# A branch hint at the head of every loop of a six-stage language-model kernel

## Chip, cores, metric

One core of a Trainium2 chip. The number that counts is the device time of one execution, in microseconds (us).

## What is computed

One block of a language model on 2 sequences of 2048 tokens, width 256, all in float32:

```python
x = tok_emb[tokens] + pos_emb[...]
for l in range(4):                       # token mixer
    x_in, x_gate = split(x @ W_in.T)     # 2 x 512 wide
    u = silu(conv4(x_in) + cb)
    hs = scan(0.95*h + 0.05*(u @ WB.T))
    y = (hs @ WC.T + Dv*u) * silu(x_gate)
    x = layernorm(y @ Wo.T + x)
h = x + attention(layernorm(x))          # 16 heads of 64, k and v from a latent of 128, causal
h = h + experts(layernorm(h))            # 8 experts; each takes the 512 tokens that score highest for it
```

## The kernel before

The program is written per engine: each of PE, DVE, ACT, POOL and SP has its own instruction stream, and they meet only at semaphores. There are six stages, one after the other, each with a loop around a long, unrolled body. "Iterations" counts the passes of that loop; most stages also have unrolled work ahead of it and behind it.

| stage | loop lines | iterations | roughly from, to (us) |
|---|---|---|---|
| token mixer | L191 | 2 | 0 to 938 |
| latent | L710, L726, L758, L771, L796 | 2 | 938 to 980 |
| attention | L991 (SP: L1021) | 7 | 1026 to 3106 |
| router | L1464 (SP: L1474, POOL: L1504) | 3 (SP and POOL: 4) | 3110 to 3328 |
| choice of tokens | L1893 (DVE), L1937 (PE) | 4 | 3396 to 3448 |
| experts | L2032 (SP: L2040, POOL: L2094) | 3 (SP: 4) | 3450 to 3635 |

In the token mixer one iteration is a block of 512 tokens through 8 units (4 layers, 2 sequences). In attention one iteration is a pair of heads: four jobs (2 heads, 2 sequences), numbered 0 to 3. A job has 40 steps. In a step PE computes a tile of scores (`at_ps_s`, L1264 and L1266) that runs 4 steps ahead, ACT takes its exponential (`at_e`, L1167), POOL rounds it (`at_e_hi`, L1079), DVE makes the remainder (`at_e_lo`, L1244), and PE multiplies both parts with the values (L1279, L1280, L1281; L1281 is the last matmul of a step, so 40 of them are one job). Woven between are the row maxima of the next job (L1341 on PE, L1225 on DVE) and, in jobs 1 and 3, the projections of the job after. Jobs 0 and 2 hold the same work. The loop closes behind job 3; after the seventh pass four more jobs follow, unrolled, and they belong to the last pair of heads.

On every engine a loop is a body, an addition to the loop's register, and a compare-and-branch that goes back to the head while iterations are left. The first instruction of a pass is a register instruction with the loop's line (the profile calls it FUSED_REGOPS; the order of instructions calls it ISA). A "back edge" below is a compare-and-branch that is taken; an "exit" is one that isn't.

Of the kernel before, what the change touches and what calls it, by code (L numbers as in the profile page):

```python
# [35 lines left out]
def build_token_mixer(nc, d, h_out):  # L36
# [23 lines left out]
    ROUNDS = T // BLK  # L60
# [13 lines left out]
    with ExitStack() as ctx:  # L74
# [112 lines left out]
        def run(eng, unit, finish):  # L187

            for u in range(UNITS):
                unit(0, u, True, False)  # L190
            with eng.Fori(1, ROUNDS - 1) as rnd:  # L191
                for u in range(UNITS):
                    unit(rnd, u, False, False)
            for u in range(UNITS):
                unit(ROUNDS - 1, u, False, True)
            finish(ROUNDS, -1)
# [467 lines left out]
def build_latent(nc, d, rows_in, x_t, c_t):  # L664
# [5 lines left out]
    GROUPS = TOKENS // GRP  # L670
    PAR, BANKS = 4, 2
    with ExitStack() as ctx:
# [34 lines left out]
        @block.sync  # L707
        def _(sp):
            sp.dma_start(w_down[:], d["w_kv_down"].rearrange("(k p) r -> p k r", p=P)).then_inc(w_down_in, 16)
            with sp.Fori(0, GROUPS // PAR) as rnd:  # L710
                for i in range(PAR):
                    g = rnd * PAR + i

                    sp.wait_ge(z_ready.sem, z_ready.done(g - PAR))
                    sp.dma_start(rows[i][:], rows_in[bass.ds(g * GRP, GRP), :]
                                 .rearrange("(t p) n -> p t n", p=P)).then_inc(rows_in_sem[i], 16)

        @block.gpsimd
        def _(pool):
            pool.sem_inc(rstd_ready.sem, rstd_ready.start)  # L720
            pool.memset(minus_half[:], -0.5).then_inc(ident_zero, 1)
            pool.memset(ident[:], 0.0).then_inc(ident_zero, 1)
            pool.wait_ge(ident_zero, 2)
            pool.affine_select(out=ident[:], in_=ident[:], compare_op=ALU.not_equal, fill=1.0, base=0,
                               pattern=[[-1, P]], channel_multiplier=1).then_inc(set_up, 1)
            with pool.Fori(0, GROUPS // PAR) as rnd:  # L726
                for i in range(PAR):
                    g = rnd * PAR + i
                    pool.wait_ge(stat_step.sem, stat_step.done(g))
                    pool.tensor_tensor(rstd[i][:], var_eps[i][:], minus_half[:],  # L730
                                       ALU.pow).then_inc(rstd_ready.sem, 1)

        @block.vector
        def _(dve):
# [22 lines left out]

            with dve.Fori(0, GROUPS // PAR) as rnd:  # L758
                for i in range(PAR):
                    row_stats(rnd * PAR + i, i, (rnd + 1) * 16)  # L760
                    if i % 2 == 1:
                        normalise(rnd * PAR + i - 1, i - 1)
                        normalise(rnd * PAR + i, i)

        @block.tensor
        def _(pe):
# [3 lines left out]
            pe.wait_ge(w_down_in, 16)  # L770
            with pe.Fori(0, GROUPS // PAR) as rnd:  # L771
                for i in range(PAR):
# [20 lines left out]
        def _(act):  # L793
            act.sem_inc(x_ready.sem, x_ready.start)
            act.sem_inc(c_ready.sem, c_ready.start)
            with act.Fori(0, GROUPS // PAR) as rnd:  # L796
                for i in range(PAR):
# [13 lines left out]
def build_attention(nc, d, x_t, c_t, o_t, sums):  # L811
# [38 lines left out]
    with ExitStack() as ctx:  # L850
# [133 lines left out]
        def run(eng, job):  # L984

            job(-1, HEADS_PER_ROUND - 1, -1, True, False)  # L990
            with eng.Fori(0, PAIRS - 1) as rnd:  # L991
                for hh in range(HEADS_PER_ROUND):
                    job(rnd * HEADS_PER_ROUND + hh, hh, rnd, True, True)
            for hh in range(HEADS_PER_ROUND):
                more = hh < HEADS_PER_ROUND - 1
                job((PAIRS - 1) * HEADS_PER_ROUND + hh, hh, PAIRS - 1, more, True)

        @block.sync
        def _(sp):
# [20 lines left out]
            load_v(0)  # L1020
            with sp.Fori(0, PAIRS - 1) as rnd:  # L1021
                for hh in range(HEADS_PER_ROUND):
# [345 lines left out]
def build_router(nc, d, o_t, sums, h_in, h_rows, x_rows, probs):  # L1368
# [21 lines left out]
    with ExitStack() as ctx:  # L1390
# [66 lines left out]
        def run(eng, turn):  # L1457
# [5 lines left out]
            turn(0, 0, 0, True, True, False)  # L1463
            with eng.Fori(0, ROUNDS) as rnd:  # L1464
                turn(rnd * PAR + 1, 1, rnd, True, True, True)
                turn(rnd * PAR + 2, 0, rnd + 1, True, True, True)
# [4 lines left out]
        def _(sp):  # L1471
            for s in stored:
                sp.sem_inc(s, STORED)
            with sp.Fori(0, GROUPS // PAR) as rnd:  # L1474
                for i in range(PAR):
# [13 lines left out]
        def _(pool):  # L1489
# [9 lines left out]
            for n, first in enumerate((0, LO)):  # L1499
# [3 lines left out]
                                   channel_multiplier=1).then_inc(set_up, 1)  # L1503
            with pool.Fori(0, GROUPS // PAR) as rnd:  # L1504
                for i in range(PAR):
# [202 lines left out]
def build_choice(nc, probs, n_chosen, slot_ids, slot_gates):  # L1708
# [18 lines left out]
    with ExitStack() as ctx:  # L1727
# [81 lines left out]
        def _(dve):  # L1809
# [82 lines left out]
            dve.sem_inc(hot_ready.sem, hot_ready.start)  # L1892
            with dve.Fori(0, E // 2) as rnd:  # L1893
                for i in range(2):
# [23 lines left out]
        def _(pe):  # L1918
# [17 lines left out]
            pe.sem_inc(placed.sem, placed.start)  # L1936
            with pe.Fori(0, E // 2) as rnd:  # L1937
                for i in range(2):
# [10 lines left out]
def build_experts(nc, d, x_rows, slot_ids, slot_gates, out):  # L1949
# [11 lines left out]
    with ExitStack() as ctx:  # L1961
# [68 lines left out]
        def run(eng, step):  # L2030

            with eng.Fori(0, E // 2 - 1) as rnd:  # L2032
                for i in range(2):
                    step(rnd * 2 + i, i, rnd, True)
# [4 lines left out]
        def _(sp):  # L2039
            with sp.Fori(0, E // 2) as rnd:  # L2040
                for i in range(2):
# [12 lines left out]
        def _(pool):  # L2054
# [38 lines left out]
            gather(1, 1)  # L2093
            with pool.Fori(0, E // 2 - 1) as rnd:  # L2094
                for i in range(2):
# [239 lines left out]
```

## Time and profile before

| | |
|---|---|
| time, median of 3 runs | 3640.78 us (3639.35 to 3646.89) |
| span of the profiled execution | 3635.0 us |
| what a run's median has beyond that span | 5.8 us (3640.78 less 3635.0; the profiled execution has no time of its own beside its span) |
| PE busy | 3213.2 us, 88% of the span |
| DVE, POOL, ACT busy | 79%, 52%, 46% |
| mean granted TensorE clock | 0.951 |

The span is the time from the first to the last instruction. Busy time counts work in an engine's datapath; register, branch and semaphore instructions are not in it, so a stall of an engine's instruction stream shows as idle time.

### The profile page before, as it was taken

What the parts mean: (1) busy time and instruction counts of PE and PEld (TensorE: products, weight loads), DVE (VectorE), ACT (ScalarE), POOL (GpSimd) and SP (SyncE); (2) the same over time, 40 slices, a digit from 0 to 9 for tenths busy, and PEclk for the clock granted to TensorE, in tenths of its full rate; (3) what the DMA queues carried; (4) which work ended last, traced back from release to release, by engine and by line L of the source; (5) the groups of instructions that cost most, each with busy time, mean ns of one, the idle gap of its engine ahead of it and who ended that gap; (6) DMA issues with size and microseconds to landing.
All of it is one profiled execution on the core that took longest, in us unless ns stands there. A gap on an engine that the chain in (4) does not pass through costs nothing. (4 is left out here: it accounts for less than half of the span.)

```text
span 3635.0 us, 60300 instructions
## 1 busy us (share of the span) xinstructions
PE 3213.2 (88%) x15538; PEld 2267.8 (62%) x15538; DVE 2857.0 (79%) x5139; ACT 1659.6 (46%) x3015; POOL 1880.8 (52%) x2359
## 2 busy tenths in 40 slices
PE   6898999999589999999999999999999999785487
PEld 4666766666366666666666666666666666464376
DVE  6988888988588778878878778788778888565754
ACT  4444444444245545555555555545555555100054
POOL 3546455544345656656656566556566667201044
PEclk9999999999899999999999999999999999897589
DMA  3000000000100000000000000000000000441044
GB/s 119 21 7 24 1 25 6 12 1 1 62 6 13 10 10 12 9 12 11 9 12 12 9 11 11 11 9 11 11 11 11 10 8 12 148 152 41 8 136 99
DMA packets 66735, 100.28 MB, mean 28 GB/s; under 512 B 12112, under 2 KB 44112, under 8 KB 66128
## 3 DMA queue, kind: packets, MB, share of 16 engines
q1 hardware_dynamic: 48208, 74.11, 6.7%
q0 software_dynamic: 7680, 12.59, 1.7%
q10 hardware_dynamic: 10496, 9.51, 0.8%
q8 instruction: 146, 2.39, 0.3%
q14 instruction: 205, 1.68, 0.2%
HBM read 62.37 MB, written 33.82 MB: 26 GB/s over the span
## 5 line engine op out<-in xcount | busy, mean ns | idle before, releaser
L1079 POOL TENSOR_SCALAR at_e_hi<-at_e 128x512 fp32r<-128x512 f32 (+3 forms) x1280 | 827.7, 652 | 713.7 <-ACT at_e L1167 560.4
L1167 ACT ACTIVATE at_e<-at_ps_s 128x512 f32<-128x512 f32 (+3 forms) x1280 | 672.8, 530 | 639.3 <-PE at_ps_s L1266 325.1
L1225 DVE TENSOR_REDUCE at_part_max<-at_ps_max 128x1 f32<-128x512 f32 (+3 forms) x1280 | 754.1, 602 | 156.6 <-PE at_ps_max L1344 83.5
L1244 DVE TENSOR_TENSOR at_e_lo<-at_e,at_e_hi 128x512 fp32r<-128x512 f32 (+3 forms) x1024 | 719.0, 709 | 47.5 <-POOL at_e_hi L1079 42.5
L1341 PE MATMUL at_ps_max<-at_k_hh,at_q_hl 128*128 128x512 f32 (+3 forms) x1280 | 536.7, 434 | 70.7 <-DVE at_part_max L1225 48.6
L1279 PE MATMUL at_ps_o<-at_e_hi,at_v_hi 128*66 128x512 f32 (+3 forms) x1280 | 497.8, 389 | 11.8 <-DVE at_e_lo L1244 10.2
L1264 PE MATMUL at_ps_s<-at_q_hl,at_k_hh 128*128 128x512 f32 (+3 forms) x1280 | 481.3, 376 | 27.6 <-issue 22.1
L1266 PE MATMUL at_ps_s<-at_q_hm,at_k_lo 128*128 128x512 f32 (+3 forms) x1280 | 474.6, 371 | 0.0
L1281 PE MATMUL at_ps_o<-at_e_hi,at_v_lo 128*66 128x512 f32 (+3 forms) x1280 | 468.0, 366 | 0.0
L1280 PE MATMUL at_ps_o<-at_e_lo,at_v_hi 128*66 128x512 f32 (+3 forms) x1280 | 466.9, 365 | 0.0
L1068 POOL TENSOR_TENSOR at_e_lo<-at_e,at_e_hi 128x512 fp32r<-128x512 f32 (+2 forms) x256 | 335.3, 1310 | 47.2 <-POOL at_e_hi L1079 38.0
L428 DVE SCALAR_TENSOR_TENSOR tm_u<-tm_xin,tm_conv_w,tm_u 128x512 f32<-128x512 f32 x384 | 318.3, 849 | 44.8 <-ACT tm_xin L329 35.6
L1341 PEld LDWEIGHTS at_ps_max<-at_k_hh,at_q_hl 128*128 128x128 f32 x1280 | 250.4, 197 | 163.5 <-DVE at_part_max L1225 75.2
L1264 PEld LDWEIGHTS at_ps_s<-at_q_hl,at_k_hh 128*128 128x128 f32 x1280 | 246.8, 193 | 133.0 <-issue 26.0
L1266 PEld LDWEIGHTS at_ps_s<-at_q_hm,at_k_lo 128*128 128x128 f32 x1280 | 246.6, 193 | 39.5
L577 PE MATMUL tm_ring_a<-tm_x_hi,tm_w_in_hi 128*128 128x512 f32 x512 | 220.9, 431 | 45.5 <-DVE tm_x_lo L490 26.0
L609 PE MATMUL tm_ring_d<-tm_w_out,tm_u 128*128 128x256 f32 x1024 | 232.4, 384 | 7.8 <-POOL tm_u L307 7.6
L1281 PEld LDWEIGHTS at_ps_o<-at_e_hi,at_v_lo 128*66 128x66 f32 x1280 | 177.8, 139 | 91.9 <-issue 2.6
L1280 PEld LDWEIGHTS at_ps_o<-at_e_lo,at_v_hi 128*66 128x66 f32 x1280 | 179.7, 140 | 72.8 <-issue 10.5
L609 PEld LDWEIGHTS tm_ring_d<-tm_w_out,tm_u 128*128 128x128 f32 x1024 | 195.3, 192 | 40.6 <-POOL tm_u L307 9.8
L1279 PEld LDWEIGHTS at_ps_o<-at_e_hi,at_v_hi 128*66 128x66 f32 x1280 | 184.7, 144 | 52.4 <-DVE at_e_lo L1244 25.8
L282 POOL TENSOR_TENSOR tm_rstd<-tm_var_eps,tm_minus_half 128x4 f32<-128x4 f32 x32 | 33.6, 1050 | 336.7 <-DVE tm_var_eps L467 336.6
(262 smaller groups left out, 5856.8 us busy)
## 6 DMA issues: line engine op xcount, KB each, us to landing
attention_t<-at_o_sb SPq DMA_DIRECT2D x128, 128.0 KB
ro_o_slab<-attention_t SPq DMA_DIRECT2D x8, 2048.0 KB, 11.1
ex_w_up<-in_w_up SPq DMA_DIRECT2D x8, 768.0 KB, 4.1
ex_w_dn<-in_w_dn SPq DMA_DIRECT2D x8, 768.0 KB, 6.0
tm_done<-in_w_in SPq DMA_DIRECT2D x8, 512.0 KB, 5.1
h_mixed<-tm_done SPq DMA_DIRECT2D x8, 512.0 KB, 2.8
la_rows<-h_mixed SPq DMA_DIRECT2D x8, 512.0 KB, 4.5
ro_rows<-h_mixed SPq DMA_DIRECT2D x8, 512.0 KB, 5.3
```

The lines of the kernel that those rows point to most:

```text
L609: mm = pe.matmul(ring_d[n % D_RING][:, j, :], y[:, c, t * P:(t + 1) * P], w_out[:, l, c, :], start=(c == 0), stop=(c == IC - 1))
L1068: pool.tensor_tensor(e_lo[sn % E_RING][:, off:], e[sn % E_RING][:, off:], e_hi[sn % E_RING][:, off:].bitcast(F32), ALU.subtract).then_inc( ...
L1079: pool.tensor_scalar(e_hi[sn % E_RING][:, off:], e[sn % E_RING][:, off:], 1.0, 1.0, ALU.mult, ALU.mult).then_inc(e_rounded.sem, 1)
L1167: act.activation(e[sn % E_RING][:, off:], ps_s[sn % S_RING][:, off:], ACT.Exp, scale=SCALE).then_inc(e_ready.sem, 1)
L1225: dve.tensor_reduce(part_max[:, i, u:u + 1], ps_max[n % MAX_RING][:, 0:w], AX.X, ALU.max).then_inc(max_read.sem, 1)
L1244: dve.tensor_tensor(e_lo[sn % E_RING][:, off:], e[sn % E_RING][:, off:], e_hi[sn % E_RING][:, off:].bitcast(F32), ALU.subtract).then_inc(e ...
L1264: pe.matmul(out[:, off:], k_hh[h][:, keys], q_hl[h][:, queries], start=True, stop=False)
L1266: mm = pe.matmul(out[:, off:], k_lo[h][:, keys], q_hm[h][:, queries], start=False, stop=not diagonal)
L1279: pe.matmul(out[:, off:], v_hi[b][:, kc, h, :], e_hi[i][:, off:], start=(kc == 0), stop=False)
L1280: pe.matmul(out[:, off:], v_hi[b][:, kc, h, :], e_lo[i][:, off:], start=False, stop=False)
L1281: pe.matmul(out[:, off:], v_lo[b][:, kc, h, :], e_hi[i][:, off:], start=False, stop=(s in ENDS)).then_inc(pv_done.sem, 1)
L1341: mm = pe.matmul(out[:, 0:w], q_hl[hn][:, i * P:(i + 1) * P], k_hh[hn][:, u * QB:u * QB + w], start=True, stop=not diagonal)
```

## The change

Every loop, on every engine that runs it, gets one new instruction: a branch hint, the first instruction of each pass, which names the loop's own closing branch and says that it is likely taken. 16 lines of the source change, all in the way of these; 27 hints are added (6 on PE, 6 on DVE, 5 each on ACT, POOL and SP). Nothing else is added, removed or moved.

```diff
@@ build_token_mixer, run()
-            with eng.Fori(1, ROUNDS - 1) as rnd:
+            with nc.Fori(1, ROUNDS - 1, engines=(eng.engine,), hint_back_edge=True) as rnd:
...
@@ build_latent, DVE
-            with dve.Fori(0, GROUPS // PAR) as rnd:
+            with nc.Fori(0, GROUPS // PAR, engines=(dve.engine,), hint_back_edge=True) as rnd:
...
@@ build_attention, run()
-            with eng.Fori(0, PAIRS - 1) as rnd:
+            with nc.Fori(0, PAIRS - 1, engines=(eng.engine,), hint_back_edge=True) as rnd:
...
@@ build_attention, SP
-            with sp.Fori(0, PAIRS - 1) as rnd:
+            with nc.Fori(0, PAIRS - 1, engines=(sp.engine,), hint_back_edge=True) as rnd:
...
```

PE, at the head of the attention loop (`at_ps_m` and `at_ps_s` are its accumulators in PSUM); a + marks what the change adds, between the branch into the loop and the first register instruction of a pass:

```order
 L1355 MATMUL at_ps_m<-at_ident_r,at_minus_max 66x128 x4
 L991 UNCONDITIONAL_BRANCH
+L991 BRANCH_PREFETCH_HINT
 L991 ISA
 L1259 ISA
```

The hint is the only new row; the closing branch stands 1684 rows further down, unchanged.

DVE, at the head of the same loop (`at_e_lo` is the remainder of the exponentials):

```order
 L1244 TENSOR_TENSOR at_e_lo<-at_e,at_e_hi 128x256
 L991 UNCONDITIONAL_BRANCH
+L991 BRANCH_PREFETCH_HINT
 L991 ISA
 L1209 ISA
```

Again one row, and its closing branch is 714 rows further down.

## Rows read from the trace of the kernel before

**Rows 1.** Page, span and busy times of the engines

```profile
span 3635.0 us, 60300 instructions
PE 3213.2 (88%) x15538; PEld 2267.8 (62%) x15538; DVE 2857.0 (79%) x5139; ACT 1659.6 (46%) x3015; POOL 1880.8 (52%) x2359
```

**Rows 2.** Instructions of line 991, 1552 to 1557 us: ns (min/median/max), start; q: sequencer

```profile
L991 PEldq COMPARE_BRANCH  x1: 4165/4165/4165, 1552.3 to 1552.3; - x1
...
L991 ACTq COMPARE_BRANCH  x1: 45/45/45, 1553.1 to 1553.1; - x1
L991 DVEq COMPARE_BRANCH  x1: 63/63/63, 1553.1 to 1553.1; - x1
...
L991 POOLq COMPARE_BRANCH  x1: 45/45/45, 1553.9 to 1553.9; - x1
L991 ACTq FUSED_REGOPS  x1: 68/68/68, 1555.9 to 1555.9; - x1
L991 DVEq FUSED_REGOPS  x1: 85/85/85, 1556.1 to 1556.1; - x1
L991 PEldq FUSED_REGOPS  x1: 68/68/68, 1556.6 to 1556.6; - x1
L991 POOLq FUSED_REGOPS  x1: 68/68/68, 1556.7 to 1556.7; - x1
```

**Rows 3.** Instructions of line 2032, 3495 to 3510 us

```profile
L2032 PEldq COMPARE_BRANCH  x1: 207/207/207, 3503.2 to 3503.2; - x1
L2032 PEldq FUSED_REGOPS  x1: 68/68/68, 3503.4 to 3503.4; - x1
```

**Rows 4.** DMA queues, 1552.33 to 1817.7 us: packets, MB, share of 16 engines

```profile
q8 instruction: 14, 0.23, 0.4%
q14 instruction: 23, 0.19, 0.2%
```

**Rows 5.** DMA queues, 3503.1 to 3579.3 us (whole answer on queues)

```profile
q0 software_dynamic: 3108, 4.32, 31.1%
q1 hardware_dynamic: 2304, 6.83, 25.9%
```

**Rows 6.** Waits of PE, 1285 to 2875 us: us in total, times, longest

```profile
PE at_ps_s L1264 <- issue: 21.9, 6, 4.1
```

**Rows 7.** Timeline of PE, 1551 to 1562 us: start, us, instruction

```profile
1557.00 0.79 PE L1264 MATMUL at_ps_s<-at_q_hl,at_k_hh 128*128 128x512 f32 x1 [4.14 <-issue]
1557.59 0.63 PE L1266 MATMUL at_ps_s<-at_q_hm,at_k_lo 128*128 128x512 f32 x1
...
1561.27 0.40 PE L1266 MATMUL at_ps_s<-at_q_hm,at_k_lo 128*128 128x512 f32 x1
```

**Rows 8.** Windows of L1281, first six job 0: us, busy, PEclk, DMA share, GB/s

```profile
1552.88:1623.14 70.26, 15.13 (x40) 5.75 (x40) 0.93 0.04 10
...
sum 413.16, PE 90.60 PEld 34.30; mean PE 15.10 PEld 5.72
```

**Rows 9.** The same windows for the six job 2 that follow

```profile
sum 388.06, PE 88.17 PEld 33.81; mean PE 14.69 PEld 5.63
```

**Rows 10.** The same for job 0 behind the loop's exit

```profile
2873.59:2938.01 64.42, 14.75 (x40) 5.64 (x40) 0.97 0.04 10
```

**Rows 11.** Instructions of line 191, 466 to 476 us

```profile
L191 PEldq COMPARE_BRANCH  x1: 3473/3473/3473, 469.0 to 469.0; - x1
```

**Rows 12.** Windows of L609: the mixer unit with the back edge, and its like

```profile
457.07:487.98 30.91, 7.07 (x32) 6.07 (x32) 0.89 0.06 20
679.61:707.48 27.87, 7.60 (x32) 5.91 (x32) 1.00 0.06 20
```

**Rows 13.** Instructions of line 991, 2872 to 2879 us: the exit

```profile
L991 PEldq COMPARE_BRANCH  x1: 76/76/76, 2873.0 to 2873.0; - x1
```

**Rows 14.** DMA queues, 1806.8 to 1818.4 us

```profile
DMA packets 0, 0.00 MB, mean 0 GB/s; under 512 B 0, under 2 KB 0, under 8 KB 0
```

**Rows 15.** DMA queues, 2873 to 2892 us

```profile
q8 instruction: 1, 0.02, 0.3%
```

More of the change, by code:

```diff
@@ L709, in _ @@
             sp.dma_start(w_down[:], d["w_kv_down"].rearrange("(k p) r -> p k r", p=P)).then_inc(w_down_in, 16)
-            with sp.Fori(0, GROUPS // PAR) as rnd:
+            with nc.Fori(0, GROUPS // PAR, engines=(sp.engine,), hint_back_edge=True) as rnd:
                 for i in range(PAR):
@@ L725, in _ @@
                                pattern=[[-1, P]], channel_multiplier=1).then_inc(set_up, 1)
-            with pool.Fori(0, GROUPS // PAR) as rnd:
+            with nc.Fori(0, GROUPS // PAR, engines=(pool.engine,), hint_back_edge=True) as rnd:
                 for i in range(PAR):
@@ L770, in _ @@
             pe.wait_ge(w_down_in, 16)
-            with pe.Fori(0, GROUPS // PAR) as rnd:
+            with nc.Fori(0, GROUPS // PAR, engines=(pe.engine,), hint_back_edge=True) as rnd:
                 for i in range(PAR):
@@ L795, in _ @@
             act.sem_inc(c_ready.sem, c_ready.start)
-            with act.Fori(0, GROUPS // PAR) as rnd:
+            with nc.Fori(0, GROUPS // PAR, engines=(act.engine,), hint_back_edge=True) as rnd:
                 for i in range(PAR):
@@ L1463, in run @@
             turn(0, 0, 0, True, True, False)
-            with eng.Fori(0, ROUNDS) as rnd:
+            with nc.Fori(0, ROUNDS, engines=(eng.engine,), hint_back_edge=True) as rnd:
                 turn(rnd * PAR + 1, 1, rnd, True, True, True)
@@ L1473, in _ @@
                 sp.sem_inc(s, STORED)
-            with sp.Fori(0, GROUPS // PAR) as rnd:
+            with nc.Fori(0, GROUPS // PAR, engines=(sp.engine,), hint_back_edge=True) as rnd:
                 for i in range(PAR):
@@ L1503, in _ @@
                                    channel_multiplier=1).then_inc(set_up, 1)
-            with pool.Fori(0, GROUPS // PAR) as rnd:
+            with nc.Fori(0, GROUPS // PAR, engines=(pool.engine,), hint_back_edge=True) as rnd:
                 for i in range(PAR):
@@ L1892, in _ @@
             dve.sem_inc(hot_ready.sem, hot_ready.start)
-            with dve.Fori(0, E // 2) as rnd:
+            with nc.Fori(0, E // 2, engines=(dve.engine,), hint_back_edge=True) as rnd:
                 for i in range(2):
@@ L1936, in _ @@
             pe.sem_inc(placed.sem, placed.start)
-            with pe.Fori(0, E // 2) as rnd:
+            with nc.Fori(0, E // 2, engines=(pe.engine,), hint_back_edge=True) as rnd:
                 for i in range(2):
@@ L2030, in run @@
         def run(eng, step):
-            with eng.Fori(0, E // 2 - 1) as rnd:
+            with nc.Fori(0, E // 2 - 1, engines=(eng.engine,), hint_back_edge=True) as rnd:
                 for i in range(2):
@@ L2039, in _ @@
         def _(sp):
-            with sp.Fori(0, E // 2) as rnd:
+            with nc.Fori(0, E // 2, engines=(sp.engine,), hint_back_edge=True) as rnd:
                 for i in range(2):
@@ L2093, in _ @@
             gather(1, 1)
-            with pool.Fori(0, E // 2 - 1) as rnd:
+            with nc.Fori(0, E // 2 - 1, engines=(pool.engine,), hint_back_edge=True) as rnd:
                 for i in range(2):
```

## The prediction

> **What bounds the kernel now.** The page comes first: PE is busy for 88% of a span of 3635.0 us, DVE for 79% [rows 1]. So PE sets the pace, and what the change can touch is time in which PE has nothing to do. The change is to branches, so the instructions of the loops' own lines come next. In the attention loop PE's taken back edge at 1552.3 us lasts 4165 ns, and the first instruction of the next pass starts at 1556.6. On the other three engines the branch is recorded as short, but they are just as late: DVE branches at 1553.1 and goes on at 1556.1, ACT from 1553.1 to 1555.9, POOL from 1553.9 to 1556.7 [rows 2]. The register instruction that is late waits for no semaphore. The short expert loop shows what a back edge costs otherwise: 207 ns, and the next pass begins 0.2 us after its branch [rows 3].
>
> The DMA queues say what the long ones wait for. One pass of attention has 14 packets of 16 KB on q8 and 23 of 8 KB on q14, both of the kind "instruction" [rows 4]: the bodies don't stay in the engines and are read again in every pass. From 3503.1 to 3579.3 us, in which PE takes two back edges of the expert loop or leaves it, there is no row of that kind [rows 5]. So a back edge is cheap where the head is still in the engine, and costs some 3 to 4 us where it must be read, because the read starts only when the branch has been taken.
>
> What this does to PE is the row of its waits: from the first to the last back edge of attention, L1264 waits 21.9 us in 6 waits that nothing but "issue" ends, the longest 4.1 [rows 6]. The timeline has one of them: 4.14 us ahead of the matmul at 1557.00. The next matmul of 512 columns takes 0.63 us, and a like one at 1561.27 takes 0.40 [rows 7]: behind the pause PE runs at the lower of its two clock levels (1.2 GHz, against 2.4) for some microseconds.
>
> **The change, part by part.** First, what a full success is worth. The jobs measure it without a model. Six job 0 (those behind a back edge) take 413.16 us together, the first of those shown 70.26 [rows 8]. Six job 2 of the same passes, with the same work and no back edge, take 388.06 [rows 9]. The difference is 25.1 us, 4.2 per back edge: 21.9 of pause [rows 6], and 3.2 of slow clock. The check on it is the job 0 that is unrolled behind the exit: 64.42 us [rows 10], and a job 2 is 388.06 / 6 = 64.7. So job 0 loses nothing but the back edge, and PE, which sets the pace, would gain all of it.
>
> Second, the mixer. Its loop has one back edge, and PE's branch there lasts 3473 ns [rows 11]. The unit it falls into takes 30.91 us, its like in the next round 27.87 [rows 12]: 3.0 us. Here the same holds for the pause and the clock together. The other four loops have back edges like the expert loop's [rows 3], and nothing to gain. Together 25.1 + 3.0 = 28.1 us.
>
> Third, what is left of a back edge. A hinted one shouldn't be cheaper than one whose head is there: 0.2 us in [rows 3], against 76 ns of a branch not taken [rows 13]. Seven of them leave 7 x 0.13 = 0.9 us.
>
> Fourth, the hint itself. The trace has no such instruction. Its nearest rows are the register instruction at the head, 68 to 85 ns [rows 2], and the taken branch of 207 ns [rows 3]. PE executes 21 hints (2 + 2 + 7 + 3 + 4 + 3 passes): between nothing, as PE's instruction stream runs ahead of its matmuls (PE's branch at 1552.3 stands ahead of matmuls that end at about 1552.9, where the first window of [rows 8] begins), and 21 x 0.207 = 4.3 us. I take 0.2 us: it lies nearest to the register instruction (21 x 0.07 = 1.5), nearly all of it under queued matmuls. If that cover were gone it would be the 1.5.
>
> Fifth, is there time to read the head early? For the engines with 8 KB packets yes: from 1806.8 to 1818.4 us, the 11.6 us up to a back edge, nothing at all is read [rows 14]. The queues are empty, and a read that takes 3 us when it is late would lie there unseen.
>
> Sixth, the exits. The hint says "taken" in the last pass too, and is wrong there. If the head is read in place of the code behind the loop, that code must be read late. Now the exit costs PE 76 ns [rows 13], and between 2873 and 2892 us only one 16 KB packet comes in [rows 15], so PE works for microseconds from code it already has. The cost is between nothing, if reading goes on in sequence once the branch has been decided, and one full pause (4.2) for each exit. I take nothing: the remaining code in hand is the cover. If it is gone, see the rivals.
>
> Sum: 28.1 - 0.9 - 0.2 = 27.0 us off. Against the profiled span that is 3608.0; runs have 5.8 us more at the median, so **3613.8 us**.
>
> The Trainium skill, "Runtime: NRT & Kernel Launch", section "Instruction fetch mechanics", says that a taken branch whose target isn't among the pages held forces a read of it before execution can go on; the trace agrees, with 4165 ns against 207. The same section says of the instruction memory "Prefetch is purely sequential". By that sentence a hint could change nothing and the time would be 3640.8, the first rival below.
>
> **The rivals.** *The hint does nothing* (chance 0.14). What the rows show is only that reads now come late at back edges [rows 2]; nothing in the trace shows that the reading can be steered. The body is long (1684 rows on PE from hint to branch), and the hint may be forgotten by its end. Time 3640.8. Against it: the queues stand idle before the branch [rows 14], so only the knowledge is missing, and the hint carries it.
>
> *Right at back edges, wrong at exits* (0.17). Each wrong exit costs a pause like a back edge. For the two long loops that is 4.2 + 3.0 = 7.2 us, time 3621.0. If all six stages pay it, 7.2 + 4 x 4.2 = 24.0, time 3637.8. For it: the code behind the exit must be read at some time. Against it: it isn't needed at once [rows 15], and the short loops read nothing in their passes [rows 5].
>
> *Some engines only* (0.10). If the others still stop, the wait moves to them. ACT is back at 1555.9 and PE at 1556.6 [rows 2], PE's score banks are drained by ACT, and PE gets no further than about two steps ahead. A step is 64.7 / 40 = 1.6 us. If PE alone is freed, it gains about 0.7 us and part of a step, some 1.5 of 4.2 per back edge: 7 x 1.5 = 10 us, time 3631. PE would then wait for `at_e`, and the timeline would name ACT in place of "issue".
>
> *Slower: the hint spoils the sequential reading* (0.09). The hint stands at the head of the body, thousands of instructions ahead of its branch. If the reader goes for the target as soon as it is told, the block that comes next isn't there when PE arrives, once per pass, and the head that was read early is overwritten before it is used. The back edges then stay as they are and each pass gains a second pause of 28.1 / 7 = 4.0 us. Place: one block behind the head. In the two long loops there are 9 passes: +36 us, time 3677. It is slower by more than can be told from two such pauses on (8 us), as nothing is won against them. For it: nothing but the distance; against it: a hint that names a branch by its place can be kept until that place comes up.
>
> **How the numbers follow.** The forecast (back edges hidden, exits free) has 0.50; its own range is 3612 to 3618, from the whole 28.1 kept (3612.7) to hints at their upper bound (28.1 - 0.9 - 4.3 = 22.9 kept, 3617.9). The exit rival reaches to 3637.8, the partial one lies at 3631. Up to there it is 0.77; to leave out no more than 0.2 the range must touch the case of no effect at 3640.8. Below, I allow for 5 us more than the sum, since DVE's and POOL's own pauses may show in waits that job 2 does not price. So 3608 to 3641. A difference of 0.2% (7.3 us) is about the least that a measurement of this kernel can tell from no change: faster by more 0.75 (0.50 + 0.10 + 0.15 of the exit rival), within 0.16 (0.14 + the rest of the exit rival), slower 0.09.
>
> **What the profile after would show.** If right: PE's back edges at L991 at 0.2 to 0.3 us in place of up to 4.2, no "issue" wait of L1264 above 0.5, six job 0 at 64.7 to 65.0 us each, granted clock in them 0.97, as in [rows 10], in place of 0.93 [rows 8]; the number of instruction packets per pass hardly changed, but one 16 KB packet on q8 ahead of the branch and none begun behind it. The unit of the mixer at 27.9. At the exit at L991 a branch as short as now, and no pause in the 20 us behind it. If the exits pay, there is one "issue" wait of 3 to 4 us on PE within a block behind 2873 less what was won. If the hint does nothing, all of [rows 2] stays. If it spoils the reading, a pause of 3 to 4 us stands behind each head. The prediction fails if reads can't be steered, or if a wrong hint at an exit costs more than the one pause I allow it as a rival.

## The result and the profile after

The changed kernel takes 3632.23 us (median of 8 runs, 3627.27 to 3638.35), the kernel before in runs on the same chip 3642.53 (8 runs, 3638.98 to 3647.16). The ratio is 0.9973 with a 95% interval of 0.9963 to 0.9983: about 10 us faster where 27 were forecast. The time lies inside the range of 3608 to 3641; the forecast of 3613.8 was missed by 18 us.

The page of the changed kernel, to be read against [rows 1]:

```profile
span 3625.4 us, 60396 instructions
PE 3212.8 (89%) x15538; PEld 2264.3 (62%) x15538; DVE 2862.7 (79%) x5139; ACT 1661.1 (46%) x3015; POOL 1876.2 (52%) x2359
```

The span is 9.6 us shorter, with the same work in it. Now the hint itself: instructions of line 991 in the changed kernel, 1545 to 1556 us (columns as in [rows 2]):

```profile
L991 PEldq COMPARE_BRANCH  x1: 342/342/342, 1550.7 to 1550.7; - x1
L991 PEldq BRANCH_PREFETCH_HINT  x1: 36/36/36, 1551.1 to 1551.1; - x1
...
L991 DVEq COMPARE_BRANCH  x1: 68/68/68, 1551.5 to 1551.5; - x1
...
L991 DVEq FUSED_REGOPS  x1: 85/85/85, 1552.1 to 1552.1; - x1
```

PE's back edge took 4165 ns in [rows 2] and takes 342; DVE is back 0.6 us behind its branch, not 3.0. The hint costs 36 ns. PE's other five back edges of attention take 349 or 350 ns, and the mixer's takes 477. The instruction queues show how. First the changed kernel in the 17.7 us behind its branch (1550.7 to 1568.4), then the kernel before in the same stretch behind its own (1552.3 to 1570):

```profile
q8 instruction: 2, 0.03, 0.7%
q14 instruction: 3, 0.02, 0.4%
```

```profile
q8 instruction: 3, 0.05, 1.3%
q14 instruction: 6, 0.05, 0.9%
```

One 16 KB packet and three 8 KB packets fewer: one per engine. In the 20.7 us ahead of the branch both kernels have 1 and 2 packets. So the number read ahead hasn't grown; I take it that the last one read there is now the head of the body, where it used to be the code behind the loop. (The trace names no addresses, so that last point is inferred.) The prediction's sign for it, one 16 KB packet ahead of the branch and none begun behind it, came only by half: two still begin behind the branch.

The waits of PE from the first to the last back edge of attention (1285 to 2862 us; us in total, times, longest), to be read against [rows 6]:

```profile
PE at_ps_max L1341 <- DVE at_k_lo L1213: 18.4, 12, 1.9
PE at_ps_o L1279 <- DVE at_e_lo L1244: 14.4, 28, 1.1
```

The 21.9 us at L1264 are gone (what is left of that row is 1.3 us in 3 waits, the longest 0.4). But in the kernel before these two rows, over the same passes, read

```profile
PE at_ps_max L1341 <- DVE at_k_lo L1213: 12.2, 8, 1.9
...
PE at_ps_o L1279 <- DVE at_e_lo L1244: 6.3, 12, 0.9
```

so 14.3 us of waiting for DVE have come in. The timeline of PE at the first hinted back edge shows the order of events; to be read against [rows 7]:

```profile
1289.65 0.49 PE L1264 MATMUL at_ps_s<-at_q_hl,at_k_hh 128*128 128x512 f32 x1 [0.42 <-issue]
...
1292.78 0.32 PE L1341 MATMUL at_ps_max<-at_k_hh,at_q_hl 128*128 128x128 f32 x1 [1.23 <-DVE at_k_lo L1213]
```

The pause is 0.42 us, not 4.14, and the matmuls right behind it are not at the lower clock; 3 us later PE waits 1.23 us for DVE.

The windows of L1281 for job 0 (columns as in [rows 8]), first and third of six and the sum:

```profile
1289.25:1354.74 65.49, 14.66 (x40) 5.56 (x40) 0.97 0.04 10
...
1812.25:1878.91 66.66, 14.88 (x40) 5.65 (x40) 0.95 0.04 10
...
sum 394.73, PE 88.18 PEld 33.51; mean PE 14.70 PEld 5.58
```

and for job 2, against [rows 9]:

```profile
1944.19:2008.85 64.66, 14.65 (x40) 5.66 (x40) 0.97 0.05 13
2204.92:2271.47 66.55, 14.87 (x40) 5.64 (x40) 0.95 0.05 12
...
sum 393.00, PE 88.40 PEld 33.86; mean PE 14.73 PEld 5.64
```

Job 0 has lost 18.4 us (413.16 to 394.73), not 25.1, and job 2, which the change doesn't touch, has become 4.9 us longer (388.06 to 393.00). The odd jobs stay at 783.2 and 783.5 together. Attention gives 13.3 us. That is one pair of profiles. Over all profiles here, the six passes take 1584.5 to 1588.3 us in the six whose PE has no hint there (before, e2, e3, e7, e12, e16), and 1571.0 to 1573.8 in seven with hints on all engines (the changed kernel, e1, e5, e11, e13, e14, e15), so the gain is 10.7 to 17.3 us by the pair.

Where do two job 2 with the same instructions differ by 1.9 us? Windows of all of PE's work (us, PE busy, PEclk, DMA share, GB/s), each job cut at +12 and +30 us. The short one:

```profile
1944.19:1956.19 12.00, 10.03 (x48) 0.86 0.16 40
1956.19:1974.19 18.00, 15.83 (x87) 1.00 0.04 9
```

and the long one:

```profile
2204.92:2216.92 12.00, 9.30 (x50) 1.00 0.16 41
2216.92:2234.92 18.00, 15.71 (x75) 0.81 0.04 9
```

Each has a stretch at the lower clock level. In the short job it falls into the first 12 us (clock 0.86), where PE waits for DVE in any case: 48 matmuls against 50 are done, nearly the same. In the long job it falls into the stretch behind (0.81), where PE has work without a pause: 75 matmuls against 87, and the job ends 1.9 us later. It is also longer there: 0.81 over 18 us is 3.4 us less of full clock, 0.86 over 12 is 1.7. A hinted job 0 has it there too, shorter; the one of 65.55 us that begins at 2074.09:

```profile
2074.09:2086.09 12.00, 9.04 (x48) 1.00 0.11 27
2086.09:2104.09 18.00, 16.28 (x81) 0.91 0.04 9
```

So of the 1.9 us some 0.9 come from where the stretch lies (65.55 against 64.66) and 1.0 from its double length. All twelve even jobs of the changed kernel fit: the three with the stretch in the first 12 us take 64.66 to 64.75, the six with 0.91 behind that 65.49 to 65.82, the three with 0.81 there 66.55 to 66.66. In the kernel before, all six job 2 have it in the first 12 us; the one that begins at 1688.39:

```profile
1688.39:1700.39 12.00, 10.04 (x48) 0.86 0.16 40
1700.39:1718.39 18.00, 15.86 (x87) 1.00 0.04 10
```

Five of its six job 0 had two: one right behind the pause, and a second behind the first 12 us, here in the one of [rows 8]:

```profile
1564.88:1582.88 18.00, 15.67 (x72) 0.81 0.07 17
```

The sixth, the shortest (67.60), had none behind the first 12 us. The hint takes away the pause and the first of the two; a stretch behind the first 12 us stays.

The mixer: windows of L609 in the changed kernel, the unit with the back edge and then two units of the third round, against the 30.91 of [rows 12]:

```profile
456.95:484.91 27.96, 7.07 (x32) 6.08 (x32) 0.94 0.06 21
732.68:761.47 28.79, 7.07 (x32) 6.08 (x32) 0.94 0.00 1
761.47:790.06 28.59, 7.07 (x32) 6.08 (x32) 1.00 0.01 2
```

and those two units of the third round in the kernel before:

```profile
735.49:762.69 27.20, 7.07 (x32) 6.08 (x32) 1.00 0.00 1
762.69:790.12 27.43, 7.07 (x32) 6.08 (x32) 1.00 0.00 1
```

3.0 us are won at the back edge, as forecast, and 2.8 lost again in the third round (28.79 + 28.59 against 27.20 + 27.43). The waits of DVE from 704 to 780 us in the changed kernel have a row that the kernel before doesn't have:

```profile
DVE tm_mean_var L465 <- issue: 2.5, 1, 2.5
```

DVE stops for 2.5 us, about 75 us behind the loop's exit, while an 8 KB instruction packet comes in. PE then waits 1.95 us for `tm_z_hat`. The stop ends at 766.4, so it lies in the second of the two units. The first is longer too, at a granted clock of 0.94, and that isn't the stop's doing: in e1 below, where the mixer has no hint and DVE no stop, the same two units take

```profile
735.29:764.10 28.81, 7.07 (x32) 6.08 (x32) 0.94 0.00 1
764.10:790.88 26.78, 7.07 (x32) 6.08 (x32) 1.00 0.01 1
```

and e3, e4, e7 and e9 have the like. Against them the stop costs 1.8 us (28.59 against 26.78); the other 1.0 of the 2.8 is where the lower clock fell.

Last the router: windows of L1620 (its last matmul of a group of tokens; seven of eight groups). The kernel before, fourth and sum:

```profile
3199.71:3223.74 24.03, 15.53 (x65) 1.00 0.44 154
...
sum 169.86, PE 114.78; mean PE 16.40
```

and the changed one:

```profile
3187.43:3213.65 26.22, 17.73 (x65) 0.87 0.40 141
...
sum 171.20, PE 116.37; mean PE 16.62
```

A group takes 24.0 to 24.3 us or 25.0 to 26.3, and the longer ones have the lower granted clock; the changed kernel has more of them. With the first group and the work up to the experts' first product (`ex_ps_m`) the stretch is 366.2 us in place of 362.5: 3.7 lost.

The account of this pair of profiles (another pair, e11 and e12 below, differs by 11.9 us in place of 9.6): attention -13.3, mixer's last three rounds +0.6 (-3.0 at the back edge, +2.8 in the two units of the third round, +0.8 in other units), router +3.7, all else -0.6; together -9.6. In the other pair attention gives 16.1, the mixer 0.4, and the router takes 4.7.

### The profile page after: what moved, and what is told of

Read it like the earlier page. It is cut to its first block and busy times, and to the rows that moved or that the text cites. A ratio compares the mean times of both kernels' runs of the same rounds, so it can differ in the third digit from the quotient of the medians.

```text
span 3625.4 us, 60396 instructions
## 1 busy us (share of the span) xinstructions
PE 3212.8 (89%) x15538; PEld 2264.3 (62%) x15538; DVE 2862.7 (79%) x5139; ACT 1661.1 (46%) x3015; POOL 1876.2 (52%) x2359
## 5 line engine op out<-in xcount | busy, mean ns | idle before, releaser
L1244 DVE TENSOR_TENSOR at_e_lo<-at_e,at_e_hi 128x512 fp32r<-128x512 f32 (+3 forms) x1024 | 730.4, 720 | 51.7 <-POOL at_e_hi L1079 48.3
L1264 PE MATMUL at_ps_s<-at_q_hl,at_k_hh 128*128 128x512 f32 (+3 forms) x1280 | 476.8, 372 | 7.3 <-ACT at_e L1167 4.2
L1281 PE MATMUL at_ps_o<-at_e_hi,at_v_lo 128*66 128x512 f32 (+3 forms) x1280 | 465.8, 364 | 0.0
L1264 PEld LDWEIGHTS at_ps_s<-at_q_hl,at_k_hh 128*128 128x128 f32 x1280 | 244.7, 191 | 109.4 <-ACT at_e L1167 14.3
L609 PE MATMUL tm_ring_d<-tm_w_out,tm_u 128*128 128x256 f32 x1024 | 232.6, 384 | 7.8 <-POOL tm_u L307 7.6
L1281 PEld LDWEIGHTS at_ps_o<-at_e_hi,at_v_lo 128*66 128x66 f32 x1280 | 177.2, 138 | 92.2 <-issue 3.1
L1280 PEld LDWEIGHTS at_ps_o<-at_e_lo,at_v_hi 128*66 128x66 f32 x1280 | 179.5, 140 | 71.9 <-issue 10.7
L609 PEld LDWEIGHTS tm_ring_d<-tm_w_out,tm_u 128*128 128x128 f32 x1024 | 195.2, 192 | 41.0 <-POOL tm_u L307 10.2
L307 POOL TENSOR_TENSOR tm_u<-tm_u,tm_gate 128x512 f32<-128x512 f32 x128 | 190.3, 1516 | 35.6 <-DVE tm_u L501 35.6
```

The source lines that it names most:

```text
L609: mm = pe.matmul(ring_d[n % D_RING][:, j, :], y[:, c, t * P:(t + 1) * P], w_out[:, l, c, :], start=(c == 0), stop=(c == IC - 1))
L1244: dve.tensor_tensor(e_lo[sn % E_RING][:, off:], e[sn % E_RING][:, off:], e_hi[sn % E_RING][:, off:].bitcast(F32), ALU.subtract).then_inc(e ...
L1264: pe.matmul(out[:, off:], k_hh[h][:, keys], q_hl[h][:, queries], start=True, stop=False)
L1280: pe.matmul(out[:, off:], v_hi[b][:, kc, h, :], e_lo[i][:, off:], start=False, stop=False)
L1281: pe.matmul(out[:, off:], v_lo[b][:, kc, h, :], e_hi[i][:, off:], start=False, stop=(s in ENDS)).then_inc(pv_done.sem, 1)
```

## The experiments

All ratios are to the kernel before, from runs on the same chip, with 95% intervals. "Attention loop" is the stretch of the six passes from the first back edge to the exit: 1584.5 us before, 1571.2 in the changed kernel.

**Each part alone.** Hints in attention only (L991, L1021), in the mixer only (L191), and in the four short stages only:

```diff
 # e1: hint_back_edge=True at L991 and L1021, False elsewhere
 # e2: True at L191 alone
 # e3: True everywhere but L191, L991 and L1021
+            with nc.Fori(0, PAIRS - 1, engines=(eng.engine,), hint_back_edge=True) as rnd:
```

> Hints in the attention loop alone (all five engines). My own sum (every pause at a back edge won, nothing given back) says 25 us off, near 3617. The theory of the clock says: the six pauses go, but spells at the lower clock level now fall on work in some jobs, so only 12 to 16 us come off (3627 to 3630), and single jobs 2 of a pass are 1 to 2 us longer than 64.7 while jobs 0 are near 65.6. The theory of wrong exits says the attention part is won whole and what is missing in the full change is lost at exits elsewhere: 21 to 25 us off.

> Hints in the token mixer's loop alone. My own sum says 3.0 us off (3639.5). The theory of wrong exits says nothing comes off (within 1 us of before): the unit with the back edge falls from 30.9 to 27.9 us, and DVE stands still for 2.6 us some 75 us behind the exit, as it must read a block late. The theory of the clock alone would have no stop of DVE there, only a spell at the lower clock level in one of the units of the last round, if it happens to fall there again.

> Hints in the four short loops alone (latent, router, choice, experts). The theory that a hint in a loop whose head is held anyway costs nothing but its own 0.04 us gives no change (3640 to 3643). The theory that the short loops pay for what the full change lost after attention gives 3 to 4 us more than before.

Measured: attention 3629.35, 0.9965 [0.9952, 0.9979], 13 us faster; mixer 3644.64, 1.0008 [0.9999, 1.0017]; short stages 3644.04, 1.0005 [0.9996, 1.0015]. In e1 job 0 sums to 394.7 and job 2 to 395.5 us, four of the six at 66.5 to 66.6. In e2 the unit with the back edge is 27.93 us and the two units behind the exit 57.33, with the same stop of 2.5 us on DVE: won and lost again. So the whole gain is attention's, and the mixer's hints are worth nothing that can be measured as they stand. The 3.0 us of the mixer's back edge are one pair as well: without a hint there the unit takes 30.1 to 31.6 us in the profiles, and the mixer's last three rounds 659.2 to 662.2; e2 has 662.0.

**The exit.** The same hint in the two long loops, but its target is decided by a register that says whether this is the last pass, so that it is right at the exit too. No other loop has a hint:

```diff
+        nc.regs_alu(last, registers, end - 1, op=ALU.is_ge)
+        reg = last[eng.engine] if hasattr(last, "__getitem__") else last
+        loc = eng.mark_branch_hint_location(reg)
...
+        eng.br_lt(registers, end, on_true=f"{name}_loop", on_false=f"{name}_end").branch_hint(loc)
```

> Hints in the two long loops, on all engines, but each pass tells whether it is the last (a register says taken or not taken), so the hint is right at the exit too; one more register instruction per pass. The theory of wrong exits says that DVE's 2.6 us stop in the mixer's last round is gone, and that this kernel is some 2 to 3 us faster than the one with hints in attention alone (near 0.9958 of before, 3627). The theory that exits are free says the mixer gives its 3 us in both forms and nothing changes against the full change (0.9973).

Measured: 3628.76, 0.9955 [0.9942, 0.9968]. DVE's stop behind the mixer is gone (0.2 us in place of 2.5 in its row), and the three windows of the mixer are

```profile
458.51:486.31 27.80, 7.55 (x32) 5.91 (x32) 1.00 0.06 21
735.18:762.39 27.21, 7.07 (x32) 6.08 (x32) 1.00 0.00 1
762.39:789.93 27.54, 7.07 (x32) 6.07 (x32) 1.00 0.00 1
```

27.80 at the back edge, and 54.75 for the other two. This shows that the wrong direction at the exit made the stop: all six profiles with the mixer's plain hint have it, and no other has. The last three rounds take 658.55 us, 0.6 less than the best and 3.6 less than the worst of the unhinted ones. In the time of the whole kernel e5 can't be told from e1 or from e13 below (their intervals overlap).

Attention's exit was not free of it, but it was cheap. In the changed kernel PE, 7 us behind its exit, has a row that the kernel before lacks (waits of PE, 2860 to 2890 us):

```profile
PE at_ps_max L1341 <- issue: 1.4, 1, 1.4
```

A 16 KB instruction packet lands 1.5 us before that wait ends. The job behind the exit takes 64.33 us even so, 64.42 in [rows 10]. In e1 it is POOL that stops there, for 2.6 us until 20 us behind PE's exit, and in e13 ACT, for 2.1 us until 49 us behind it; e5 has none of them. The prediction's sign "no pause in the 20 us behind it" did not come.

**Which engines.** Attention's hints on PE alone, and on all but PE:

```diff
+            with nc.Fori(0, PAIRS - 1, engines=(eng.engine,), hint_back_edge=eng.engine == PE_ENGINE) as rnd:   # e6
+            with nc.Fori(0, PAIRS - 1, engines=(eng.engine,), hint_back_edge=eng.engine != PE_ENGINE) as rnd:   # e7
```

> A hint on PE alone, in the attention loop alone. PE's branch falls from 4 us to 0.35; the other four still read late. If PE's own pause is all that binds, as much comes off as with all hints (13 us). If the other three engines' pauses bind as well, PE waits for at_e (ACT) or at_e_lo (DVE) some 2 us instead, jobs 0 are 67 to 68.5 us, and 3 to 7 us come off.

> Hints in the attention loop on DVE, ACT, POOL and SP, not on PE. PE sets the pace, and its branch still lasts 3.3 to 4.2 us: nothing comes off (3640 to 3643), jobs 0 at 67.6 to 70.3. If the others' lateness behind the back edge was part of what a job 0 costs, it comes down to some 67 us and up to 6 us come off.

Measured: PE alone 3633.85, 0.9976 [0.9967, 0.9984]; the others alone 3642.21, 0.9998 [0.9990, 1.0007]. The timeline of PE in e6 (its lines are one further down), behind a pause of only 0.51 us, shows who binds then:

```profile
1295.60 0.47 PE L1342 MATMUL at_ps_max<-at_k_hh,at_q_hl 128*128 128x128 f32 x1 [3.64 <-DVE at_k_lo L1214]
```

PE waits 3.64 us for `at_k_lo`, since DVE still reads its head late (it is back 3.3 us behind its branch). Job 0 sums to 405.7 us in e6 and 414.3 in e7: 7.4 of the 18.4 come from PE's hint alone, nothing from the others' alone, the rest only from both. In e6 job 2 sums to 392.3, 4.2 more than before. (The prediction named ACT as the engine PE would wait for; it is DVE.) The instruction queues follow the hints: in the 17.7 us behind PE's branch e6 has 2 packets on q8 and 6 on q14, e7 has 3 and 3, so q8 is PE's and q14 that of DVE, ACT and POOL.

**Are early pauses free?** After these runs I held that a pause at the start of a job costs nothing, as it only moves the stretch at the lower clock to where PE waits anyway. The test is 20 counts on an unused semaphore on PE at the start of jobs 0 and 2, with attention's hints:

```diff
+                if runs and more and h == 0:
+                    for _ in range(20):
+                        pe.sem_inc(paused, 1)
```

> Hints in the attention loop (as the run with hints in attention alone), and on PE 20 increments of a semaphore nobody waits for at the start of job 0 and job 2: some 2 us in which PE issues nothing, just ahead of its own wait for at_k_lo (1.2 to 1.9 us). The theory of the clock: in jobs without such a pause the spell at the lower level comes 14 us into the job and costs 0.9 to 1.9 us; with a pause at the start it comes 4 to 5 us into the job, where PE waits anyway. So all jobs 2 are 64.7 to 65.3 and none 66.6, jobs 0 at most 65.5, and the whole is not slower than with hints alone (3625 to 3630), though 14 pauses were added. Without that theory 14 pauses of 1 to 2 us cost 10 to 25 us (3640 to 3655).

Measured: 3683.17, 1.0107 [1.0089, 1.0125], slower by 39 us. The row of waits, 1285 to 2900 us:

```profile
PE at_ps_s L1265 <- issue: 56.8, 12, 7.4
```

and PE's first back edge of attention (the lines are one further down; instructions of line 992, 1294 to 1302 us):

```profile
L992 PEldq COMPARE_BRANCH  x1: 3302/3302/3302, 1295.0 to 1295.0; - x1
```

The twelve waits are of two kinds. The six at job 2 are 2.6 to 2.7 us: the 20 counts follow each other every 0.15 us, 3.0 us in all, as meant. The six at job 0 are 5.9 to 7.4, and there the counts are only a part. PE's hint stands at the head (it is recorded, 40 ns), but the back edge is as slow as without it: the six take 2.8 to 4.1 us, where the unhinted ones of [rows 2] and its like take 3.3 to 4.2, and three 16 KB packets come in behind the first of them, as in the kernel before. DVE, ACT and POOL, with the same hints, are back within 0.6 us. So at job 0 this run doesn't test the theory. At job 2 it does: all six are 67.0 to 67.2 us, where 64.7 to 65.3 was expected, so of a pause of 2.6 us there 2.4 are paid, and the theory in that form falls. (Job 0 sums to 432.2 and job 2 to 402.7.) What the placing of the lower clock costs isn't measured by this run.

Why the hint failed on PE is open. Two things differ from e1, where the same hint works: the counts stand right behind it, and PE's body is 40 rows longer. The other engines' streams are as in e1. No run takes the two apart.

**Written out.** No loop, so no back edge and no hint: attention alone, attention and mixer, and all stages. (`Fori` becomes Python's `range`. SP's own loop in attention, L1021, stays in the first two.)

```diff
-            with eng.Fori(0, PAIRS - 1) as rnd:
+            for rnd in range(PAIRS - 1):
```

> The attention loop written out seven times: no back edge, no exit and no hint there, all else as before. My own sum says 25 us off (3617), all jobs 0 at 64.7. The theory of the clock says no more than 14 to 20 us come off, since spells at the lower level still fall on work, although no branch is left in the stage; jobs 0 at 64.4 to 64.8 where no long spell falls on them. The theory that a hinted back edge still costs some 0.9 us each would show as 5 to 6 us more won here than in the run with hints in attention alone.

> Both long loops written out, mixer and attention: no back edge, no exit, no hint in them. The run with attention written out gave 0.991. The mixer's pause was measured as 3.0 us, so 3 us more should come off (0.990, 3605.5), plus a microsecond or two for addresses that need no register arithmetic. If the mixer gains nothing even so, its 3 us go into something else than a wrong exit (the clock).

> Every loop of the program written out, the four short ones too. Their back edges cost 0.2 to 0.3 us each and their heads are held, so 1 to 3 us more should come off than with the two long loops written out (0.9889): 0.988 to 0.9885. If reading code that was held before costs something, it is no faster than that run.

Measured: 3608.90, 0.9910 [0.9895, 0.9925]; 3602.57, 0.9889 [0.9875, 0.9903]; 3596.00, 0.9864 [0.9846, 0.9881], 49 us faster than before and the fastest of all. In e4 the sums are 388.77 us for job 0 and 389.67 for job 2: here job 0 is at last worth as much as job 2, 24.4 us less than in [rows 8]. So the 25 us I had priced are in the program; the hints take a bit over half of them. The odd jobs are 4.4 us shorter as well (778.8), which no back edge explains. The page of e10 and its instruction queues:

```profile
span 3594.7 us, 47584 instructions
...
q8 instruction: 125, 2.05, 0.2%
q14 instruction: 122, 1.00, 0.1%
```

It has 12,700 fewer instructions to execute than before (14,391 register instructions fewer, as addresses are constants, and 2,133 more that only wait or count), and it reads fewer instruction packets than the loops do (146 and 205 before, 141 and 188 in the changed kernel): a body that doesn't stay in the engine is read in every pass anyway. Code read straight on shows no stop of the kind seen at back edges. How much of the 49 us is the missing register instructions and how much the missing back edges, no run separates.

**The same kernels again.** No edit:

> The changed kernel once more, for a second profile. The theory of the clock says that the sum of the six jobs 0 is the same as in the first (394.7), that DVE's stop of 2.6 us in the mixer's last round is there again, and that some jobs 2 are again 66.6 us and others 64.7, but not the same ones. If the lengths are a matter of the code alone, the same jobs are long: those of passes 1, 4 and 5.

> The kernel before once more, for a second profile. Jobs 0 sum to 413 to 416 us, jobs 2 lie at 64.7 with at most one or two near 65.8, none at 66.6; the mixer has no stop of DVE behind its exit.

Measured in one run each: 3630.3 and 3642.16, spans 3628.4 and 3640.3. In e11 jobs 2 number 3 and 4 take 66.5 and 66.6 us, in the first profile numbers 4 and 5 (and 65.82 for number 1). The same instructions, other jobs: which job is long is not written in the code. The sum is nearly the same, 391.7 and 393.0. Job 0 sums to 395.7 (394.7 in the first), and DVE's stop of 2.5 us in the mixer is there again. In e12 job 0 sums to 414.7 and job 2 to 389.2, with one job of 65.8 and none of 66.6, and DVE has no stop. The router takes 366.6 and 366.2 us in e11 and in the first profile of the changed kernel.

**The router.** It was 3.7 us longer in the changed kernel and e11, and 3.4 in e5, which has no hint there. The hints in the two long loops alone (e13); the changed kernel with 12 and 24 counts of an unused semaphore on PE at the head of the router's stage (e14, e15); and the kernel before with 12 (e16):

```diff
 # e13: hint_back_edge=True at L191, L991 and L1021 alone
 # e14, e15, e16: build_router, PE, ahead of the first turn
             pe.wait_ge(constants, 2 + PAR)
+            for _ in range(12):
+                pe.sem_inc(paused, 1)
```

> Hints in the token mixer and in attention alone; every other loop as before. In the changed kernel the router takes 366.2 us, 3.7 more than in the kernel before, though its own hints alone leave it at 363.2. Theory A (the moment at which PE arrives decides, not the router's own code): the router takes 366 here too, without any hint in it, and the time is that of the changed kernel, 3629 to 3633. Theory B (the router's own hints cost it, once attention is shorter): 362.5 and about 3627.

> The changed kernel with 12 counts on an unused semaphore on PE, at the head of the router's stage, so that PE comes to its first matmul some tenths of a microsecond later (PE must wait there for other engines in part, so it may be less). Theory A (the moment decides): the router's second pair of groups can go back to 24.1 and 24.0 us, and the router to 362.5; time 3627 to 3629. Theory B (the hints there cost it): stays at 366 plus the delay, 3632.

> The same with 24 counts, about twice the delay. Theory A: of this run and the one with 12 counts at least one has the router near 362.5 plus the delay. Theory B: both at 366 plus the delay.

> The kernel before with the same 12 counts, no hint anywhere. Theory A: the router may go either way, 362.5 or 366 with groups of 25.4 and 26.2 us in place of 24.1 and 24.0; 366 here would show it without any hint in the program. Theory B: 362.5 plus the delay.

Measured: 3631.54, 0.9968 [0.9955, 0.9981]; 3632.67, 0.9977 [0.9966, 0.9987]; 3632.34, 0.9973 [0.9960, 0.9985]; 3642.45, 0.9999 [0.9989, 1.0008]. The first group ends 48.4 and 48.3 us behind attention's end in e14 and e15, and 47.8 and 48.2 in the two profiles without counts: 12 counts and 24 give the same. Windows of the second and third group in e14 (the line is L1623):

```profile
3138.29:3163.95 25.66, 17.96 (x65) 0.87 0.42 145
3163.95:3190.22 26.27, 17.65 (x66) 0.87 0.39 141
```

The second group is long here and in e15, 24.31 us in the changed kernel. In e16, without any hint in the program, the fourth group is 25.67 where it was 24.03, and the seven groups take 171.07, as in the changed kernel (its first group stays short, 46.2, so the stretch is 363.2). But the counts can't be given as the cause. The kernel before itself has another pattern in its second profile (e12: first group 47.7 in place of 46.3, the seven 167.9 in place of 169.9), and e4, with the router untouched and neither hint nor count in it, has the pattern of e16 (46.2, then 25.66 for the fourth group, 171.09 for the seven). So the pattern moves from one execution to the next, with hints or without. Theory A wanted more, and didn't get it: the whole stretch is 366.4 and 365.2 us in e14 and e15, where one should have gone back to 362.5, and 363.9 in e13, where it should have been 366. Of the runs here, all above 365 have hints in both long loops and none without them is above 363.9, and e5 shows that it takes none in the router; the router's own hints cost it nothing (363.2 in e3). What in the two loops leads to the longer pattern stays open. All written out (e10), the groups stand at 23.9 to 24.1 from end to end and the stretch is 356.2. Why those groups never fall into the long pattern is open; I didn't vary it.

e13 has one thing more, the stop behind the mixer's exit at another price. Windows of the two units in the third round, then PE's row in e13 and in the changed kernel:

```profile
733.75:760.95 27.20, 7.07 (x32) 6.09 (x32) 1.00 0.00 1
760.95:796.13 35.18, 7.07 (x32) 6.08 (x32) 0.85 0.00 1
```

```profile
773.23 1.97 PE L565 MATMUL tm_ring_a<-tm_ident,tm_z_hat 128*128 128x128 f32 x8 [3.38 <-DVE tm_z_hat L476]
```

```profile
772.31 1.09 PE L565 MATMUL tm_ring_a<-tm_ident,tm_z_hat 128*128 128x128 f32 x8 [1.95 <-DVE tm_z_hat L476]
```

DVE's stop is 2.7 us here, hardly more than 2.5. But PE waits 3.38 us in place of 1.95, and its eight small matmuls behind it take 1.97 us in place of 1.09: PE is at the lower level (granted clock 0.85 over the unit). The first unit has no lower clock here. e15 has nearly the same two units (27.2 and 35.3). So there are two matched comparisons. Where the unit ahead of the stop has the lower clock, the stop costs 1.8 us (28.59 against 26.78). Where it hasn't, the lower clock comes right behind the stop, and the price is 7.8 (35.18 against the 27.43 of the kernel before).

## Why the prediction was wrong

**The mechanism: right for this kernel.** Reads were late at back edges, and the hint takes the lateness away on all engines. In attention PE's branch is 342 to 350 ns in place of up to 4165, the hint 36 ns. For the changed kernel the rival "the hint does nothing" falls, and so does the one that spoils the sequential reading: no pause stands behind a head. But on PE of e9 the first rival is what happened, with the hint in place. The sentence of the Trainium skill, "Runtime: NRT & Kernel Launch", section "Instruction fetch mechanics", that prefetch is purely sequential does not hold for this kernel with hints: 3 and 6 packets behind a back edge became 2 and 3, and PE's branch fell to 342 ns. Its statement on the unhinted taken branch held (4165 ns before).

**First step, attention: the term that was mis-sized.** I wrote that "job 0 loses nothing but the back edge", and that it would come out as job 2 does, for 25.1 us. It measured 13.3 in the pair of profiles (16.1 in the second pair). Of the 11.8 missing, 6.7 are what six hinted job 0 still take beyond the old job 2 (394.73 - 388.06), 4.9 the job 2 that got longer, and 0.2 the odd jobs. The pause itself did go, 21.9 to 1.3 us. I took the price of the pause from a difference between jobs, and so counted the clock as if it belonged to the pause. What the windows show is that each even job has a stretch at the lower level either way: in the old job 2 it lay in the first 12 us, where PE waits for DVE and it is nearly free; in the hinted jobs it lies behind the first 12 us in nine of twelve, where it isn't. The old job 0 had one at the pause and one behind it, and only the first went with the pause. I also used one undisturbed job (64.42) and the job 2 as proof of what a hinted job 0 would take, though with the pause gone the job 2 changed too. That the written-out kernel comes to 388.77 and 389.67 shows that such a job 0 can be had, but not by the hint. What decides when the lower level is granted stays open.

**Second step, the mixer.** The 3.0 us came at the back edge in this pair (30.91 to 27.96). That it came to the tenth is luck: the unhinted unit takes 30.1 to 31.6 us by the profile.

**Third and fourth, residue and hint.** I allowed 0.13 us for a hinted back edge. The branch takes 0.35 us and PE pauses 0.42 at the first, against 0.2 in [rows 3]; that is at most 0.3 more per back edge, 2 us in all, and what falls on attention lies within the 6.7 above. The hints themselves cost nothing that shows: e3 has 12 of PE's 21, in the four short stages, at 1.0005.

**Fifth, time to read early: right.** In attention all four engines are back within 0.6 us of their branch (DVE in the mixer within 1.1, where it was 3.1).

**Sixth, the exits: wrong for the mixer, and for attention right in the price alone.** I looked at 20 us behind attention's exit and took nothing for all. A stop comes behind both exits, on one engine or another: DVE, 75 us behind the mixer's, and PE, 7 us behind attention's, where 1.4 us didn't lengthen the job. (That it comes where the code already read runs out fits the packets but isn't shown.) That is the second rival, in one of its two loops at a price: 1.8 us, or 7.8 with the lower clock, where I had said 3.0. With the clock's 1.0 it cancels the second step; e2 shows no gain (1.0008), and e5 has no stop.

**Not in the sum: the router.** +3.7 us, from more groups at a lower granted clock. It isn't the router's own hints (e3, e5). The pattern of groups differs even between two profiles of one kernel (before and e12); what makes the whole longer here isn't shown.

The third rival, some engines only, describes e6, and there came out at 9 us for my 10. That is luck: the terms were others, 7.4 in job 0 less 4.2 in job 2, some outside the six passes, and not through ACT.

## What to carry to other kernels

A branch hint turns a back edge whose head must be read again from 3 to 4 us into a third of one, if every engine of the loop has it. Look at the branch itself in the trace afterwards: in e9 PE's branch stayed slow with the hint in place. Name the right direction at the exit too, or look behind it, on each engine, for the stop (7 to 75 us here). Where the body is long enough to be read in every pass anyway, writing the loop out gave more: 0.9889 for the two long loops and 0.9864 for all, against 0.9973 with hints. And don't price a pause by comparing two jobs of a throttled engine as if one were a fixed floor: here, when the pause went, stretches at the lower clock fell into work that had been free of them.

## What the runs showed of the hardware

- A wrong hint is paid late: 2.5 to 2.7 us of DVE, 75 us behind the branch that was named wrongly.
- Which of the router's groups run at 24 and which at 26 us, with 65 or 66 matmuls recorded in each, differs between two executions of the same kernel (before and e12).
- The same stop of an engine costs 1.8 or 7.8 us, by whether the granted clock falls behind it (0.85 over the unit) or had been low in the unit ahead (0.94, then 1.00).
- An even job of attention takes 64.7, 65.5 to 65.8 or 66.6 us, by whether its stretch at the lower clock lies in the first 12 us, behind them (0.91 over 18 us), or behind them at double length (0.81).
- Twenty counts in a row take PE's instruction stream 3.0 us. With them right behind the hint, PE's six back edges of attention lasted 2.8 to 4.1 us in spite of it, while the other engines' hints worked.
